# One scan for both channel halves, a product on GpSimd, and a last residual in SBUF, in a Mamba block with a quantized linear layer

## The chip, the cores and the metric

The kernel runs on one core of a Trainium2 chip. The metric is the device time of one execution, in microseconds. TensorE does the matrix products and transposes, VectorE, ScalarE and GpSimd the rest; GpSimd also issues the DMAs that add to their destination, and SyncE's queue (SP) the plain ones.

## The reference, cut to what matters

The input x is 16 sequences of 256 tokens of 128 features. The first layer normalises x, runs a selective scan over it, normalises the sum of residual and output with weights, normalises again and adds to x. The second layer quantizes normalised activations and weights to fp8 values (with one scale over all tokens), multiplies them, normalises, and adds to x.

```python
x_in, z = split(layernorm(x) @ W_in + b_in)          # 256 channels each
x_conv = silu(causal_conv(x_in, 4 taps) + conv_b)
Bm, Cm = split(x_conv @ W_xp + b_xp)                 # 16 states each
delta  = softplus(x_conv @ W_dt + b_dt)
dA  = exp(delta[..., None] * A)
dBx = (delta * x_conv)[..., None] * Bm[:, :, None, :]
h_t = dA_t * h_(t-1) + dBx_t                         # per channel and state
y_t = sum over states of h_t * C_t,  + D_skip * x_conv
out = (y * silu(z)) @ W_out + b_out
x = x + layernorm(block_norm(layernorm(x) + out))
x = x + layernorm(fp8(layernorm(x)) @ fp8(W).T + bias)
```

## The kernel before, in words

The sequences are handled in eight pairs. Channels lie on the partitions in two halves of 128 (h), so that one scan instruction runs over time. A pair has 16 units: eight groups g of two states (s), times the two sequences b of the pair; unit n has g = n // 2 and b = n % 2.

One unit goes through the engines like this. GpSimd lays B's two columns out as diagonal matrices (`diag_b`, line 507), one for each chunk of 128 tokens and state. TensorE multiplies u transposed (`uT`) by them (`drive_unit`, line 1007), which gives u times B with channels on the partitions, in one PSUM bank for each half; two units have banks. ScalarE makes the decays exp(delta A) of a group, first one half, then the other (`exp_decay`, line 750), with buffers for two groups. VectorE scans each half by itself, 512 columns for two states (`scan_half`, line 1224): the first column of every state has a decay of 0, which starts it anew. Two units later TensorE transposes the states back, so that tokens lie on the partitions (`transpose_states`, line 1023). For five groups ScalarE multiplies by C (`scale_c`, line 771) and DMAs issued by GpSimd add the terms in SBUF (`add_terms`, line 523); for the groups 3, 6 and 7 VectorE multiplies and adds (`add_direct`, line 1247). GpSimd sums the parts (`sum_states`, lines 532 and 534) into a tile of its own, ysumT.

Around the units stand the front of the next pair (norm, input products, convolution, silu, delta, u, B and C) and the back of the last one (y, gate, output product, three norms, h2). Each engine has its own instruction stream. In each, the function `slot` runs over the units of a pair, and `steps_at` puts the front and back steps at numbered places between them; the tables POOL_STEPS, ACT_STEPS, PE_STEPS and DVE_STEPS (lines 82 to 90) hold the places. GpSimd and VectorE have two places a unit, TensorE and ScalarE three. So the order on an engine is written by hand, and an engine stands still at the first wait of its stream that isn't met. Waits are on semaphores that count events.

GpSimd makes diagonals three units ahead (LEAD), with four buffers; there are four buffers of states. At the end of the stream for a pair it makes those for the first three units of the next. TensorE waits in `drive_unit` for the diagonals (`diag_ready`) and, for each half, for the scan of the unit two before. VectorE waits in `scan_half` for the decay of its half and the drive of its half.

When a pair's first layer is done its sum x1 is stored by SP to the output (line 455) and stays in x_all. The slots of pairs 1 to 6 run in a hardware loop of two slots each. The tail runs the second layer over the eight groups of 512 tokens once the scale of all tokens is known: ScalarE scales, VectorE and GpSimd round to fp8 values, TensorE multiplies, VectorE takes statistics, ScalarE normalises into `fn` (`last_norm`, line 882), and GpSimd issues a DMA that adds `fn` to the output in DRAM (`add_to_out`, line 636).

Of the kernel before, what the change touches and what calls it, by code (L numbers as in the profile page):

```python
# [47 lines left out]
PAIRS = BATCH // PAIR  # L48
TC = L // P
CH = PAIR * TC  # L50
TOK = PAIR * L
SG = 2
# [13 lines left out]
DIRECTS = 2 * TC * PAIR * len(DIRECT)  # L66
LAG_D = 2
# [72 lines left out]
def build_sandwich(nc, x, W_in, b_in, conv_w, conv_b, W_xp, b_xp, W_dt, b_dt, A_log, D_skip,  # L140
                   W_out, b_out, alpha, beta, ffn_w, ffn_b, out):
    ctx = ExitStack()
    with ctx:
# [51 lines left out]
        pre = sb("pre", [P, HALVES, TOK])  # L195
        xc = sb("xc", [P, 2, HALVES, TOK])
        sz = sb("sz", [P, 2, HALVES, TOK])
        dt_v = sb("dt_v", [P, HALVES, TOK])
        dt_e = sb("dt_e", [P, HALVES, TOK])
# [13 lines left out]
        ysumT = sb("ysumT", [P, CH, DI])  # L213
# [39 lines left out]
        fn = term_flat[:, 0:4 * TOK].rearrange("p (r n) -> p r n", r=4)  # L253
# [107 lines left out]
        x1_stored = sem("x1_stored")  # L361
        stored = [sem("added_%d" % k) for k in range(4)]
# [34 lines left out]
        def f_bank(g):  # L397

            return drive[:, g // 2 % 2, g % 2, :]

# [27 lines left out]
        def _(sp):  # L428
# [22 lines left out]
            with sp.Fori(0, PAIRS // 2) as i:  # L451
                for par in range(2):
                    pr = Pair(i * 2 + par, par)
                    sp.wait_ge(b_sum, nth(pr, 1, 1))
                    sp.dma_start(out_v[:, bass.ds(pr.v * CH, CH), :], x_k[:, bass.ds(pr.v * CH, CH), :]).then_inc(x1_stored, 16)
            sp.wait_ge(x1_stored, 16 * PAIRS)
            for k in range(4):
                sp.wait_ge(stored[k], 16 * PAIRS // 4)
# [1116 lines left out]
```

## Time and profile before

| what | us |
|---|---|
| median of 3 runs | 634.68 (633.74 to 635.59) |
| the profiled execution | 635.3 |
| its span, first to last instruction | 633.6 |
| TensorE busy | 543.9 (86%) |
| VectorE busy | 502.8 (79%) |
| ScalarE busy | 439.8 (69%) |
| GpSimd busy | 299.9 (47%) |
| mean granted TensorE clock, share of full speed | 0.932 |

The busy shares are means over a start of some 33 us, eight pair slots, and an end of some 70 us in which one engine waits for another most of the time. In the profile PE is TensorE, PEld its weight loads, DVE VectorE, ACT ScalarE, POOL GpSimd and SP SyncE; L1007 is line 1007. What an engine does in a slot is read from windows of time within the slots, not from the shares of the whole.

### The profile page before, as it was taken

What the parts mean: (1) busy time and instruction counts of PE and PEld (TensorE: products, weight loads), DVE (VectorE), ACT (ScalarE), POOL (GpSimd) and SP (SyncE); (2) the same over time, 40 slices, a digit from 0 to 9 for tenths busy, and PEclk for the clock granted to TensorE, in tenths of its full rate; (3) what the DMA queues carried; (4) which work ended last, traced back from release to release, by engine and by line L of the source; (5) the groups of instructions that cost most, each with busy time, mean ns of one, the idle gap of its engine ahead of it and who ended that gap; (6) DMA issues with size and microseconds to landing.
All of it is one profiled execution on the core that took longest, in us unless ns stands there. A gap on an engine that the chain in (4) does not pass through costs nothing.

```text
span 633.6 us, 10337 instructions
## 1 busy us (share of the span) xinstructions
PE 543.9 (86%) x2883; PEld 419.9 (66%) x2883; DVE 502.8 (79%) x1007; ACT 439.8 (69%) x884; POOL 299.9 (47%) x332
## 2 busy tenths in 40 slices
PE   6799999998999979998999889998999797861390
PEld 4467686877687857786787758786787576761130
DVE  4456688798988878798879977988979998984692
ACT  3449893989488946987498739894799676802273
POOL 3313262558263825565445716482646465401274
PEclk8979999999999999998999989998999999977555
DMA  7102451154305340346015601533043506520048
GB/s 192 41 1 42 92 103 31 35 100 91 60 18 117 68 85 1 74 80 129 1 34 99 141 12 25 108 74 75 1 96 70 117 1 129 105 51 0 17 42 92
DMA packets 23411, 41.95 MB, mean 66 GB/s; under 512 B 3777, under 2 KB 14145, under 8 KB 23361
## 3 DMA queue, kind: packets, MB, share of 16 engines
q0 software_dynamic: 13440, 35.66, 30.1%
q1 hardware_dynamic: 9920, 5.78, 3.5%
q14 instruction: 38, 0.30, 0.2%
q8 instruction: 13, 0.21, 0.1%
HBM read 3.68 MB, written 4.19 MB: 12 GB/s over the span
## 4 chain that ended last, share of the span: by engine, by line
PE 49%; DVE 16%; issue 13%; POOL 12%; ACT 6%; DMA 1%; DVEq 1%; POOLq 0%; ACTq 0%
PE drive L1007 20%; PE hT L1023 12%; DVE state L1224 6%; PE fbank L966 4%; PE fbank L948 3%; DVE acc_d L1247 3%; POOL u L495 2%; POOL ysumT L534 2%; POOL ysumT L532 2%; ACT decay L750 2%; PE bbank L1041 2%; PE fbank L955 2%; POOL state L631 1%; PE bbank L1033 1%; PE drive L948 1%
## 5 line engine op out<-in xcount | busy, mean ns | idle before, releaser
L1224 DVE TENSOR_TENSOR_SCAN state<-decay,drive 128x512 f32<-128x512 f32 x256 | 297.6, 1203 | 30.3 <-PE drive L1007 23.0
L1007 PE MATMUL drive<-diag,uT 128*128 128x256 f32 x1024 | 248.6, 387 | 0.8 <-DVE uT L1444 0.8
L750 ACT ACTIVATE decay<-delta,a_neg 128x510 f32<-128x510 f32 x256 | 170.7, 731 | 59.9 <-DVE state L1224 56.7
L1007 PEld LDWEIGHTS drive<-diag,uT 128*128 128x128 f32 x1024 | 189.2, 195 | 23.0 <-DVE uT L1444 1.0
L1023 PE MATMUL hT<-ident,state 128*128 128x128 f32 x1024 | 145.5, 281 | 25.2 <-DVE acc_d L1247 19.9
L1023 PEld LDWEIGHTS hT<-ident,state 128*128 128x128 f32 x1024 | 121.8, 145 | 57.2 <-issue 25.6
L507 POOL TENSOR_SCALAR_AFFINE_SELECT diag<-Bt 128x512 f32<-128x512 f32 x128 | 94.6, 743 | 75.4 <-PE drive L1007 62.4
L771 ACT ACTIVATE term<-hT,Ct 128x256 f32<-128x256 f32 x256 | 103.2, 486 | 7.4 <-PE hT L1023 7.3
L523 POOL DMA_DIRECT2D acc<-term x64 | 60.0, 938 | 26.7 <-DMA acc<-term 12.0
L1247 DVE SCALAR_TENSOR_TENSOR acc_d<-hT,Ct,acc_d 128x256 f32<-128x256 f32 x160 | 66.5, 469 | 6.1 <-PE hT L1023 6.0
L948 PE MATMUL fbank<-xnT,w_tap 128*128 128x512 f32 x112 | 51.6, 603 | 0.0
L559 POOL TENSOR_TENSOR bstd<-bvar,half 128x4 f32<-128x4 f32 x8 | 8.3, 1033 | 62.7 <-DVE bvar L1294 62.7
L948 PEld LDWEIGHTS fbank<-xnT,w_tap 128*128 128x128 f32 x112 | 21.7, 194 | 21.9 <-issue 21.0
L479 POOL TENSOR_TENSOR rstd<-var,minus_half 128x4 f32<-128x4 f32 x9 | 9.3, 1034 | 51.4 <-DVE var L1185 51.3
L661 ACT ACTIVATE nrm<-res,bshift,bscale 128x128 f32<-128x128 f32 x32 | 13.1, 481 | 25.9 <-DVE bshift L1278 25.9
L693 ACT ACTIVATE pre<-fbank,in_bias 128x512 f32<-128x512 f32 x14 | 9.6, 689 | 28.1 <-PE fbank L953 28.1
L559 POOL TENSOR_TENSOR bstd<-bvar,minus_half 128x4 f32<-128x4 f32 x16 | 16.5, 1030 | 24.8 <-DVE bvar L1316 14.9
L771 ACT ACTIVATE acc<-hT,Ct 128x256 f32<-128x256 f32 x64 | 25.2, 488 | 2.6 <-PE hT L1023 2.6
L532 POOL TENSOR_TENSOR ysumT<-acc 128x512 f32<-128x512 f32 x14 | 17.9, 1277 | 18.7 <-DVE acc_d L1247 18.7
L966 PE MATMUL fbank<-xc,w_dt 128*128 128x512 f32 x56 | 26.3, 592 | 0.0
L539 POOL TENSOR_TENSOR yv<-yv,sz 128x1024 f32<-128x1024 f32 x7 | 16.5, 2363 | 15.4 <-DVE yv L1253 15.4
L714 ACT ACT_TABLE_LOAD x16 | 20.5, 1283 | 1.1 <-PEq L1563 0.8
(176 smaller groups left out, 612.3 us busy)
## 6 DMA issues: line engine op xcount, KB each, us to landing
acc<-term POOLq DMA_DIRECT2D x64, 512.0 KB, 4.7
out_dram<-x_all SPq DMA_DIRECT2D x8, 256.0 KB, 2.4
out_dram<-term POOLq DMA_DIRECT2D x8, 256.0 KB, 5.4
x_all<-in_L_attn_x_dram SPq DMA_DIRECT2D x2, 256.0 KB, 3.9
state<-in_L_attn_conv_w_dram SPq DMA_DIRECT2D x1, 512.0 KB, 5.8
w_in<-in_L_attn_W_in_dram SPq DMA_DIRECT2D x1, 256.0 KB, 3.9
w_dt<-in_L_attn_W_dt_dram SPq DMA_DIRECT2D x1, 256.0 KB, 4.5
w_out<-in_L_attn_W_out_dram SPq DMA_DIRECT2D x1, 128.0 KB, 4.2
```

Source lines behind the costliest of these rows:

```text
L507: nc.gpsimd.affine_select(out=diag[:, n % DIAGS, :, :, :].rearrange("p c s t -> p (c s) t"), in_=b_cols, compare_op=ALU.is_equal, fill=0.0 ...
L523: pool.dma_start(acc[:, par, b, :, :, :], term[:, j % TERMS, :, :, :], accum_op=ALU.add)\
L532: nc.gpsimd.tensor_tensor(total, acc[:, par, b, :, 0, :], acc[:, par, b, :, 1, :], ALU.add).then_inc(ysum_part, 1)
L559: nc.gpsimd.tensor_tensor(bstd[:, :], bvar[:, :], (half if k == 0 else minus_half)[:, :], ALU.pow)\
L750: last = nc.scalar.activation(decay[:, g % DECAYS, h, :, s, 1:], delta[:, par, h, :, 1:], ACT.Exp, scale=a_neg[:, h, SG * g + s:SG * g + s ...
L771: last = nc.scalar.activation(into, hT[:, c, DI * s:DI * s + DI], ACT.Copy, scale=Ct[:, par, TC * b + c, SG * g + s:SG * g + s + 1])
L948: nc.tensor.matmul(front_bank(pr, k), w_tap[:, tap, P * k:P * k + P], xnT[:, :, tap:tap + L], start=(tap == 0), stop=False)
L966: last = nc.tensor.matmul(front_bank(pr, 4 + m), w_dt[:, h, P * m:P * m + P], xc[:, par, h, :], start=(h == 0), stop=(h == HALVES - 1))
L1007: last = nc.tensor.matmul(dst[:, :, P * c:P * c + P], uT[:, par, TC * b + c, P * h:P * h + P], diag[:, n % DIAGS, c, :, :], start=True, st ...
L1023: last = nc.tensor.transpose(hT[:, c, DI * s + P * h:DI * s + P * h + P], state[:, n % STATES, h, s, P * c:P * c + P], ident[:, :])
L1224: nc.vector.tensor_tensor_scan(state[:, n % STATES, h, :, :].rearrange("p s t -> p (s t)"), decay[:, g % DECAYS, h, b, :, :].rearrange("p ...
L1247: nc.vector.scalar_tensor_tensor(out=a, in0=src, scalar=by, in1=a, op0=ALU.mult, op1=ALU.add)\
```

## The change

For each unit there is one scan of 1024 columns over both halves. The decay tile is laid out with the halves inside the sequence, so that a unit's two halves lie behind each other; the scan waits for both halves' decay and drive, and counts twice on `scan_done`.

For the units 2, 7, 11 and 13 GpSimd makes no diagonals. It multiplies uT by B's columns into a tile `scaled` (two buffers), and TensorE transposes that into the drive banks, eight 128x128 transposes in place of the products.

The sum of states is written into acc in place of ysumT, and TensorE's y transposes read it there. `pre` shares dt_v's memory. The stores of x1 are gone: in the tail groups 0 to 5 are added into x_all by GpSimd's DMAs, group 6 by a GpSimd instruction, and the last group in halves: two chunks by ScalarE and GpSimd, two (whose products go into another bank) by VectorE. SP stores each group when its sum is there, in the order 0 to 6, late half, early half. The step tables have new places.

```diff
+FN = 4
+ADDED = PAIRS - 2
+MUL_U = (2, 7, 11, 13)
...
-POOL_STEPS = dict(front_root=(3,), front_residual=(24,), front_u=(25,), back_gate=(11,), back_affine=(21,),
-                  back_sum=(25,), sum_states=(6,), back_root=(13, 22, 27))
+POOL_STEPS = dict(front_root=(1,), front_residual=(30,), front_u=(25,), back_gate=(10,), back_affine=(20,),
+                  back_sum=(25,), sum_states=(2,), back_root=(15, 20, 25))
...
-                 front_norm=(14,), front_xnT=(23,), front_dt=(29, 30), front_exp=(35,), front_log=(37,),
-                 front_uT=(42, 46), back_norms=(32, 40, 45))
-PE_STEPS = dict(front_in=(0, 6, 15, 21), front_transpose=(23,), front_dt=(24, 28), front_bc=(37,),
-                front_ut=(40, 41), back_y=(12, 14), back_out=(19,), back_transpose=(45,))
-DVE_STEPS = dict(front_stats=(1,), front_shift=(1,), front_low=(19,), front_bc=(25,), front_delta=(24,),
-                 back_y=(8, 9), back_norms=(12, 13, 17, 21, 24, 27, 27), back_amax=(31,))
+                 front_norm=(14,), front_xnT=(23,), front_dt=(27, 30), front_exp=(34,), front_log=(35,),
+                 front_uT=(43, 45), back_norms=(31, 41, 46))
+PE_STEPS = dict(front_in=(0, 4, 16, 21), front_transpose=(23,), front_dt=(24, 28), front_bc=(34,),
+                front_ut=(40, 42), back_y=(12, 14), back_out=(18,), back_transpose=(45,))
+DVE_STEPS = dict(front_stats=(1,), front_shift=(3,), front_low=(19,), front_bc=(25,), front_delta=(22,),
+                 back_y=(7, 8), back_norms=(12, 13, 17, 21, 24, 27, 27), back_amax=(31,))
...
-        decay = sb("decay", [P, DECAYS, HALVES, PAIR, SG, L])
+        decay = sb("decay", [P, DECAYS, PAIR, HALVES, SG, L])
+        scaled = sb("scaled", [P, 2, TC, SG, DI])
...
+            for g in range(PAIRS - 1):
+                if g < ADDED:
+                    sp.wait_ge(added[g % FN], 16 * (g // FN + 1))
+                else:
+                    sp.wait_ge(f_sum, 1)
+                sp.dma_start(out_v[:, CH * g:CH * g + CH, :], x_k[:, CH * g:CH * g + CH, :]).then_inc(stored, 16)
...
+            def scale_u(pr, par, n):
+                g, b, j = n // PAIR, n % PAIR, MUL_U.index(n)
+                pool.wait_ge(bc_ready, nth(pr, 3, 2))
+                pool.wait_ge(uT_ready, nth(pr, 2, 2))
+                old = trailing(pr, par, j, 2, len(MUL_U))
+                if old:
+                    pool.wait_ge(drive_ready, nth(old[0], 2 * UNITS, 2 * MUL_U[old[2]] + 2))
+                u_t = uT[:, par, TC * b:TC * b + TC, :].unsqueeze(2).to_broadcast([P, TC, SG, DI])
+                b_t = Bt[:, par, g, b, :, :].unsqueeze(3).to_broadcast([P, TC, SG, DI])
+                nc.gpsimd.tensor_tensor(scaled[:, j % 2, :, :, :], u_t, b_t, ALU.mult).then_inc(diag_ready, 1)
...
             def diag_b(pr, par, n):
+                if n in MUL_U:
+                    scale_u(pr, par, n)
+                    return
...
-                    total = ysumT[:, TC * b:TC * b + TC, :]
+                    total = acc[:, par, b, :, 0, :]
...
+                if grp.v < ADDED:
+                    pool.dma_start(x_g, fn[:, grp.v % FN, :], accum_op=ALU.add).then_inc(added[grp.v % FN], 16)
+                elif grp.v == ADDED:
+                    nc.gpsimd.tensor_tensor(x_g, x_g, fn[:, grp.v % FN, :], ALU.add).then_inc(f_sum, 1)
+                else:
+                    half_g = x_all[:, TOK * grp.v:TOK * grp.v + TOK // 2]
+                    nc.gpsimd.tensor_tensor(half_g, half_g, fn[:, grp.v % FN, 0:TOK // 2], ALU.add).then_inc(f_sum_early, 1)
...
+                        if n in MUL_U:
+                            for s in range(SG):
+                                last = nc.tensor.transpose(dst[:, s, P * c:P * c + P],
+                                                           scaled[:, MUL_U.index(n) % 2, c, s, P * h:P * h + P], ident[:, :])
+                            continue
...
-            def scan_half(pr, par, n, h):
+            def scan_unit(pr, par, n):
...
-                    dve.wait_ge(decay_ready, nth(pr, UNITS, HALVES * g + h + 1))
-                dve.wait_ge(drive_ready, nth(pr, 2 * UNITS, 2 * n + h + 1))
...
+                    dve.wait_ge(decay_ready, nth(pr, UNITS, HALVES * (g + 1)))
+                dve.wait_ge(drive_ready, nth(pr, 2 * UNITS, 2 * n + 2))
+                nc.vector.tensor_tensor_scan(state[:, n % STATES, :, :, :].rearrange("p h s t -> p (h s t)"),
+                                             decay[:, g % DECAYS, b, :, :, :].rearrange("p h s t -> p (h s t)"),
+                                             drive[:, n % 2, :, :].rearrange("p h t -> p (h t)"), 0.0, ALU.mult, ALU.add).then_inc(scan_done, HALVES)
...
                 for n in range(UNITS):
-                    scan_half(pr, par, n, 0)
+                    scan_unit(pr, par, n)
                     steps_at(pr, par, 2 * n, front, back)
-                    scan_half(pr, par, n, 1)
```

## Rows read from the trace of the kernel before

**Rows 1.** Busy time of each engine in three stretches; instructions in brackets, granted clock behind.
```profile
33.00:97.00 64.00, 61.90 (x309) 47.74 (x310) 45.98 (x62) 49.76 (x96) 21.92 (x27) 0.95 0.33 65
147.70:486.40 338.70, 316.68 (x1723) 250.91 (x1722) 288.23 (x536) 261.29 (x516) 179.03 (x191) 0.98 0.33 67
486.40:550.00 63.60, 52.63 (x324) 45.26 (x324) 59.04 (x109) 47.59 (x102) 36.14 (x39) 1.00 0.40 81
```

**Rows 2.** Groups of instructions: busy us, mean ns of one, idle before.
```profile
L1007 PE MATMUL drive<-diag,uT 128*128 128x256 f32 x1024 | 248.6, 387 | 0.8 <-DVE uT L1444 0.8
L1007 PEld LDWEIGHTS drive<-diag,uT 128*128 128x128 f32 x1024 | 189.2, 195 | 23.0 <-DVE uT L1444 1.0 <-issue 0.5
...
L1023 PEld LDWEIGHTS hT<-ident,state 128*128 128x128 f32 x1024 | 121.8, 145 | 57.2 <-issue 25.6 <-ACT term L771 13.4 <-DVE acc_d L1247 10.4
...
L507 POOL TENSOR_SCALAR_AFFINE_SELECT diag<-Bt 128x512 f32<-128x512 f32 x128 | 94.6, 743 | 75.4 <-PE drive L1007 62.4 <-DVE Ct L1206 13.0
```

**Rows 3.** The chain that ended last, in the middle of a slot: start, us, what.
```profile
340.61 1.73 PE drive L1007 x8
342.33 0.87 PE hT L1023 x8
```

**Rows 4.** Waits of TensorE and VectorE in five slots: us in total, times, longest.
```profile
PE hT L1023 <- DVE acc_d L1247: 7.1, 10, 2.2
...
DVE state L1224 <- PE drive L1007: 6.2, 9, 1.1
DVE shift L1189 <- POOL rstd L479: 5.9, 5, 1.2
```

**Rows 5.** Groups of instructions with two operands in SBUF.
```profile
L495 POOL TENSOR_TENSOR u<-delta,xc 128x1024 f32<-128x1024 f32 x7 | 16.5, 2351 | 6.2 <-DVE delta L1213 6.2
...
L1213 DVE TENSOR_TENSOR delta<-dt_v,dt_e 128x1024 f32<-128x1024 f32 x7 | 8.4, 1203 | 0.2 <-ACT dt_e L731 0.2
...
L1462 DVE TENSOR_TENSOR ysumT<-acc 128x512 f32<-128x512 f32 x2 | 1.4, 688 | 0.0
```

**Rows 6.** Timeline ahead of the first slot, GpSimd and VectorE: start, us, what.
```profile
28.33 1.69 POOL L488 TENSOR_TENSOR xnb<-xn,bout_r 128x512 f32<-128x512 f32 x1
28.83 1.75 DVE L1439 TENSOR_TENSOR delta<-dt_v,dt_e 128x512 f32<-128x512 f32 x1
```

**Rows 7.** Timeline at the end of a slot, ScalarE and GpSimd; in brackets the idle time before.
```profile
360.25 0.57 ACT L736 ACTIVATE uT<-bbank 128x512 f32<-128x512 f32 x1
...
365.26 0.64 POOL L507 TENSOR_SCALAR_AFFINE_SELECT diag<-Bt 128x512 f32<-128x512 f32 x1 [3.06 <-PE drive L1007]
```

**Rows 8.** Timeline of the same slot, VectorE's scans and ScalarE's decay of group 4.
```profile
312.18 5.65 DVE L1224 TENSOR_TENSOR_SCAN state<-decay,drive 128x512 f32<-128x512 f32 x5
...
330.87 4.59 DVE L1224 TENSOR_TENSOR_SCAN state<-decay,drive 128x512 f32<-128x512 f32 x4
...
332.80 1.32 ACT L750 ACTIVATE decay<-delta,a_neg 128x510 f32<-128x510 f32 x2
```

**Rows 9.** The tail: timeline, the adds' and stores' own view, DMA issues to landing.
```profile
618.69 1.51 ACT L882 ACTIVATE term<-drive,fshift,frstd 128x128 f32<-128x128 f32 x4 [0.23 <-DVE fshift L1531]
...
624.80 1.28 POOL L636 DMA_DIRECT2D out_dram<-term  x1 [0.88 <-ACT term L882]
...
DMA to landing us min/median/max: 4.3/5.4/6.3
...
L455 SPq DMA_DIRECT2D out_dram<-x_all x8: 378/379/422, 152.8 to 586.4; - x8
...
acc<-term POOLq DMA_DIRECT2D x64, 512.0 KB, 4.7
out_dram<-x_all SPq DMA_DIRECT2D x8, 256.0 KB, 2.4
```

**Rows 10.** Busy time of each engine around a stretch at lower clock; granted clock behind POOL.
```profile
293.00:294.80 1.80, 0.63 (x4) 0.42 (x4) 1.80 (x5) 0.92 (x3) 1.37 (x2) 1.00 1.08 216
294.80:299.30 4.50, 4.46 (x17) 3.94 (x18) 4.50 (x8) 4.09 (x7) 0.16 (x1) 0.62 0.68 132
```

More of the change, by code:

```diff
@@ L360, in build_sandwich @@
         f_norm = sem("f_norm")
-        x1_stored = sem("x1_stored")
-        stored = [sem("added_%d" % k) for k in range(4)]
+        f_sum = sem("f_sum")
+        f_sum_early = sem("f_sum_early")
+        f_sum_late = sem("f_sum_late")
+        f_late = sem("f_late")
+        added = [sem("added_%d" % k) for k in range(FN)]
+        stored = sem("stored")
         x_v = x.rearrange("b l d -> (b l) d").rearrange("(k p) d -> p k d", p=P)
@@ L449, in _ @@
             sp.dma_start(fb_r[:, :], row(ffn_b)).then_inc(wr_loaded, 16)
[L451 to L458, printed above, removed]
+            for g in range(PAIRS - 1):
[4 more added lines that the diff above has]
+                sp.dma_start(out_v[:, CH * g:CH * g + CH, :], x_k[:, CH * g:CH * g + CH, :]).then_inc(stored, 16)
+            for k, part_done in enumerate((f_sum_late, f_sum_early)):
+                first = CH * (PAIRS - 1) + CH // 2 * (1 - k)
+                sp.wait_ge(part_done, 1)
+                sp.dma_start(out_v[:, first:first + CH // 2, :], x_k[:, first:first + CH // 2, :]).then_inc(stored, 16)
+            sp.wait_ge(stored, 16 * (PAIRS + 1))
         @block.gpsimd
@@ L749, in exp_decay @@
                 for s in range(SG):
-                    last = nc.scalar.activation(decay[:, g % DECAYS, h, :, s, 1:], delta[:, par, h, :, 1:],
+                    last = nc.scalar.activation(decay[:, g % DECAYS, :, h, s, 1:], delta[:, par, h, :, 1:],
                                                 ACT.Exp, scale=a_neg[:, h, SG * g + s:SG * g + s + 1])
@@ L878, in last_norm @@
                 act.wait_ge(f_shift, nth(grp, 1, 1))
-                if grp.after(4):
-                    act.wait_ge(stored[grp.v % 4], 16 * (grp.v // 4))
-                for j in range(CH):
-                    last = nc.scalar.activation(fn[:, grp.v % 4, DM * j:DM * j + DM],
-                                                f_bank(grp.v)[:, DM * j:DM * j + DM],
+                if grp.after(FN):
+                    act.wait_ge(added[grp.v % FN], 16 * (grp.v // FN))
+                for j in range(CH // 2 if is_last(grp) else CH):
+                    last = nc.scalar.activation(fn[:, grp.v % FN, DM * j:DM * j + DM],
+                                                f_chunk(grp.v, j),
                                                 ACT.Identity, bias=fshift[:, par, j:j + 1],
@@ L1547, in _ @@
             in_turn(tail, range(PAIRS + 2))
+            last_par, buf = (PAIRS - 1) % 2, (PAIRS - 1) % FN
+            late = fn[:, buf, TOK // 2:]
+            dve.wait_ge(f_shift, PAIRS)
+            dve.wait_ge(added[buf], 16 * ((PAIRS - 1) // FN))
+            for j in range(CH // 2, CH):
+                nc.vector.tensor_scalar(fn[:, buf, DM * j:DM * j + DM], f_chunk(PAIRS - 1, j),
+                                        frstd[:, last_par, j:j + 1], fshift[:, last_par, j:j + 1], ALU.mult, ALU.add)\
+                    .then_inc(f_late, 1)
+            dve.wait_ge(f_late, CH // 2)
+            x_late = x_all[:, PAIRS * TOK - TOK // 2:PAIRS * TOK]
+            nc.vector.tensor_tensor(x_late, x_late, late, ALU.add).then_inc(f_sum_late, 1)
 _INS = ['L0_attn_x', 'L0_attn_W_in', 'L0_attn_b_in', 'L0_attn_conv_w', 'L0_attn_conv_b', 'L0_attn_W_xp',
```

51 lines of the change are left out of this document (26 added, 25 removed).

## The prediction

> **What bounds the kernel now.** I read the busy time by stretch first. Five pair slots, between two equal events 338.7 us apart, are 67.7 us each; in them TensorE is busy 316.68 us, 63.3 a slot, VectorE 57.6, ScalarE 52.3 and GpSimd 35.8 [rows 1]. TensorE is the bound, with 4.4 us of idle time a slot; VectorE has 10.1. The last slot has no front work, and there VectorE is busy 59.04 us of 63.6 and TensorE 52.63 [rows 1]: VectorE bounds it. The groups of instructions say what TensorE does: the drive passes of line 1007 are its largest group, 248.6 us in the kernel [rows 2]. In the chain of waits the middle of a slot is TensorE without a gap: 1.73 us for a unit's eight drive passes, 0.87 for a unit's eight 128x128 transposes of line 1023 [rows 3]. The waits show what is next: in five slots TensorE waits 7.1 us for VectorE's direct sums; VectorE waits 6.2 us for drives and 5.9 for a root that GpSimd takes at the head of the slot [rows 4].
>
> **The drive of four units.** Units 2, 7, 11 and 13 lose eight passes of 1.73 us together and get eight transposes of the shape of line 1023, 0.87 [rows 3]: 0.86 us a unit, 3.44 a slot. If the weight loads set the pace, the gain would be 8 x (195 - 145) ns = 0.40 us a unit [rows 2]; the 0.87 us for eight is less than eight loads of 145 ns, so they don't for this shape, and I take 0.86. Where TensorE bounds the slot this is on the path.
>
> **The product on GpSimd.** Each of these units drops a selection of 743 ns [rows 2] and adds a multiplication of 1024 columns with two broadcast operands, which no row shows. The nearest row is the plain product of 1024, 2351 ns [rows 5]; the bounds are 1.49 us (two selections, which also read a broadcast operand) and 3.4 (twice the 1.69 us of a sum of 512 that ran against VectorE [rows 6]). I take 2.4. GpSimd gets 4 x (2.4 - 0.74) = 6.6 us more a slot, 42.4 of some 65, and the lead of three units covers it unless its queue is held. That happens at the end of the slot: the product of the next pair's unit 2 waits for uT, which ScalarE ends at 360.82 in the slot read, and behind it stand xnb (moved there), a state add, and the next slot's diagonals, root and state sums. GpSimd used to be idle for 3.06 us there, up to 365.26 [rows 7]; 2.4 us for the product and half of 2.4 for xnb make 3.6, 0.5 more than the gap. The root of the residual's norm, moved ahead of later diagonals, holds only diagonals that are several units early.
>
> **The scan of 1024.** 256 scans of 512 become 128. Runs of four and five take 4.59 and 5.65 us [rows 8], so a pair costs 2.26 to 2.3. Two sums of 512 take 2 x 688 ns, a maximum of 1024 takes 1203 [rows 5]: joining saves 0.17 there, of which scans in a row have part already. I take 2.2 us, 0.09 a unit, 1.4 a slot; bounds 0 and 0.17 a unit. In slots with front work this is on VectorE and off the path; in the last slot it counts, 1.4 us. Against it: a scan can't start on half a drive, 0.86 us later where VectorE waits for drives, 9 times in five slots [rows 4], 1.5 us a slot. And the first half now needs the second half's decay: group 4's was ready at 334.12, where unit 8's first scan, the third of the run from 330.87, began at about 333.1 [rows 8], 1.0 us sooner. Both come out of VectorE's 10.1 us of slack; behind the waiting scan stand norm steps and direct sums, and TensorE waits for those. A drive bank comes free later by half a scan; with two units of banks and 4 us a unit I charge nothing, and it costs up to 1.1 us a unit where VectorE is a whole unit behind.
>
> **The places.** The shift of the front moves behind a direct sum, so that VectorE's wait for the root, 5.9 / 5 = 1.2 us a slot [rows 4], has work in it, ahead of the sums for which TensorE waits. Exponent, logarithm, delta and uT come a step or two sooner; VectorE's first y step now stands ahead of unit 4's scan. I give the places 0.4 us of the 1.2, as VectorE itself is late next; bounds 0 and 1.2.
>
> **The residual and the sums in place.** The stores of x1 leave SP's queue in the slots, and nobody waited for them; state sums written into acc cost the same: nothing, since only the address differs. In the tail six adds into DRAM become adds into SBUF with stores behind them, one sum goes to GpSimd, and the last is split. Before, the last add issues at 624.80 and lands 5.4 us later, at 630.2 (4.3 to 6.3). After, group 5's add issues when its norm ends, at 618.69 + 1.51 = 620.2, and lands by the 4.7 us of the state adds at 624.9; SP then issues four stores of 0.38 us each, and the last lands 2.4 us later, at 628.8, 1.4 sooner [rows 9]. With 6.3 us for the new add it is 0.2 later; with 6.3 for the old one 2.3 sooner. The one sum on GpSimd and the split halves end before that. I take 1.3.
>
> **The sum.** A slot with front work: 3.44 from the drives and 0.4 from the places, less 0.8 for the new waits that reach TensorE, is 3.0 us, 64.7 for the slot. The floors are TensorE at 63.3 - 3.4 = 59.9 and VectorE at 57.6 - 1.4 = 56.2, so TensorE keeps 4.8 us of idle time. Seven such slots (the first, too, has TensorE busy 61.90 us of 64.00 [rows 1]) give 21.0, the last slot 1.4, the tail 1.3: 23.7 us. The profiled execution is 635.3 us, its span 633.6; that gives 611.6, and the median of the runs lies 0.6 below it: **611 us**.
>
> **The rivals.** *Absorbed.* Other waits take the place of TensorE's work, and its idle time has a price: after 1.8 us with 0.63 us of work the granted clock was 0.62 for 4.5 us, 1.00 before it [rows 10], so part of that ran at 1.2 GHz, and 0.38 x 4.5 = 1.7 us were lost. With one more such fall a slot and 0.5 us of new waits a slot gains 0.8: 634.7 - 7 x 0.8 - 2.7 = 626 us. For it: TensorE waits for direct sums already, and VectorE's slack shrinks. Against it: the middle of the slot is full, and that is where units 7, 11 and 13 lie.
> *Slower, by GpSimd's hold on VectorE.* While a sum ran on GpSimd from 28.33 to 30.02, VectorE's maximum of two SBUF operands took 1.75 us from 28.83 [rows 6], against 0.69 for a sum of that shape [rows 5]: it ended 0.56 us after GpSimd's. VectorE thus stands still until GpSimd's instruction ends. The new products last 2.4 us, and the front's shift, the three shifts of the norms and delta are such operations, with the scans queued behind them. Each one caught costs up to 2.4 us: at two a slot, eight slots lose 38 us and the time is 611 + 38 = 649; from 1.25 a slot the gain is gone. Against it: the products stand behind the state sums, ahead of the affine and at the slot's end, where VectorE has scans and sums that read PSUM; I expect one catch in three slots, inside the 0.8. The Trainium skill states such a rule, in "SBUF — State Buffer", section "SBUF: two separate sides": a VectorE instruction with two SBUF inputs and a GpSimd instruction that reads SBUF share a port pair, and the later one waits for the whole of the other. The rows with 1.75 and 0.69 us agree.
> *Not what it says.* The product takes 3.4 us and TensorE waits 1.0 us for it at two units a slot: 14 us back, 625 us.
> *More.* The places close TensorE's idle time to about 2 us, a slot of 62: 634.7 - 7 x 5.7 - 2.7 = 592 us.
>
> **Chances.** The forecast's own case, a gain of 2 to 4.4 us a slot, 601 to 618 us: 0.62. Absorbed, with the product's price, 0.17; more 0.07; slower by GpSimd's hold 0.10; that hold just cancelling the gain 0.04. The range of 598 to 630 holds the first two and the weight loads' bound (0.40 a unit: 7 x 1.84 = 13 us less, 624); outside it lie the other three. Within 0.3% (1.9 us, about what a measurement of this kernel can tell from no change) 0.04, slower 0.10, faster 0.86.
>
> **What would show it.** Right: a quarter of line 1007's passes gone and the new transposes at 0.87 us a unit; slots of 64 to 65 us with TensorE busy near 60; scans of 1024 at 2.2 to 2.3 us; the product at 2.4 us and GpSimd busy 42 us a slot; the last landing a good microsecond sooner behind the last norm. Wrong: shifts or delta of 1 us and more beside the products, TensorE waiting for the product at drives 2 or 7, scans waiting for decays, a granted clock under 0.9 in the slots, or slots still over 67 us though TensorE's work fell.

## The result, and the profile after

The changed kernel takes **628.49 us** (median of 5 runs, 628.1 to 630.12) against 634.68; the ratio is 0.9904, 95% interval [0.9885, 0.9923]. The gain is 6.2 us; the forecast was 23.7. The profiled execution took 628.6 us, its span is 626.8.

A slot ends with VectorE's largest-value instruction (amax_p); the timeline gives the start of each, in us. Slot 1 is the first of the hardware loop; ahead of it lie the start of the kernel and the first slot, pair 0's, which has no back work.

```
end of slot    1      2      3      4      5      6    last slot  last pair's back  span
before      164.1  229.6  298.9  366.1  435.2  502.4     559.2         590.9        633.6
after       158.8  225.0  294.5  360.7  430.1  497.8     556.2         588.0        626.8
```

So 5.3 us came up to the end of slot 1 and 3.9 behind the last pair's back (42.7 to 38.8). The five slots between, forecast to gain 15, went from 338.3 to 339.0, and the last slot, forecast to gain 1.4, lost 1.6.

The 5.3 us lie ahead of slot 1. VectorE takes a mean (`mv`) early in every slot; here are those of the first slot and of slot 1, before and after, and with the latter a delta of the start:

```profile
39.13 0.38 DVE L1183 BATCH_NORM_AGGREGATE mv<-st 128x2 f32<-128x6 f32 x4
...
103.68 0.38 DVE L1183 BATCH_NORM_AGGREGATE mv<-st 128x2 f32<-128x6 f32 x4
```

```profile
28.91 0.68 DVE L1482 TENSOR_TENSOR delta<-dt_v,dt_e 128x512 f32<-128x512 f32 x1
...
37.14 0.38 DVE L1227 BATCH_NORM_AGGREGATE mv<-st 128x2 f32<-128x6 f32 x4 [0.15 <-DVE st L1223]
...
98.24 0.38 DVE L1227 BATCH_NORM_AGGREGATE mv<-st 128x2 f32<-128x6 f32 x4
```

The first slot went from 64.6 to 61.1 us, 3.4 less where 3.0 were forecast, and the start gained 2.0. In the start the product of unit 2 waits for uT, so GpSimd's xnb, which stands behind it, runs at 33.76 and no longer beside this delta, which takes 0.68 us in place of 1.75 [rows 6].

Busy time by stretch, the answer to the last two of [rows 1] (between the same two deltas of VectorE, 339.0 us apart, and the last slot):

```profile
141.00:480.00 339.00, 305.99 (x1723) 236.53 (x1721) 290.03 (x457) 262.42 (x515) 205.63 (x191) 0.98 0.32 63
480.00:543.60 63.60, 52.23 (x312) 44.90 (x311) 58.96 (x84) 45.56 (x96) 40.64 (x39) 0.92 0.38 74
```

TensorE has 10.7 us less to do there and 33.0 us of idle time, 22.0 before. Nobody else has less; GpSimd has 26.6 us more, VectorE 1.8. The groups of instructions (answer to [rows 2, 5, 8]):

```profile
L1047 PE MATMUL drive<-diag,uT 128*128 128x256 f32 x768 | 188.0, 389 | 0.8 <-DVE uT L1487 0.8
L1063 PE MATMUL hT<-ident,state 128*128 128x128 f32 x1024 | 154.2, 286 | 38.0 <-DVE acc_d L1291 25.6 <-ACT term L806 11.1
...
L1044 PE MATMUL drive<-ident,scaled 128*128 128x128 f32 x256 | 34.2, 277 | 0.0
...
L1268 DVE TENSOR_TENSOR_SCAN state<-decay,drive 128x1024 f32<-128x1024 f32 x128 | 291.7, 2281 | 43.1 <-PE drive L1047 20.6 <-ACT decay L785 15.9 <-PE hT L1063 3.9
...
L523 POOL TENSOR_TENSOR scaled<-uT,Bt 128x1024 f32<-128x1024 f32 x32 | 67.5, 2111 | 6.7 <-DVE uT L1487 4.2 <-issue 2.5
```

The parts have nearly the sizes forecast for them: the drive passes lost 60.6 us and the new transposes take 34.2; a scan of 1024 takes 2.28 us (2.2 taken) and the product 2.11 (2.4 taken). The waits in the five slots (answer to [rows 4]):

```profile
DVE state L1268 <- PE drive L1047: 10.3, 11, 3.8
DVE state L1268 <- ACT decay L785: 9.5, 5, 1.9
...
PE hT L1063 <- DVE acc_d L1291: 12.6, 17, 2.7
PE hT L1063 <- ACT term L806: 6.6, 8, 1.0
```

TensorE now waits 12.6 us for VectorE's sums (7.1 before) and the scans wait 9.5 us for decays. The work is gone, and waits stand in its place. The experiments ask which.

### The profile page after: what moved, and what is told of

It is laid out like the page before. It is cut to its first block, busy times and chain, and to the rows that moved or that the text cites. A ratio compares the mean times of both kernels' runs of the same rounds, so it can differ in the third digit from the quotient of the medians.

```text
span 626.8 us, 10142 instructions
## 1 busy us (share of the span) xinstructions
PE 528.6 (84%) x2885; PEld 401.8 (64%) x2885; DVE 504.8 (81%) x882; ACT 440.3 (70%) x882; POOL 337.3 (54%) x332
## 4 chain that ended last, share of the span: by engine, by line
PE 35%; issue 20%; DVE 16%; ACT 14%; POOL 11%; DMA 1%; DVEq 1%; POOLq 0%; ACTq 0%; SPq 0%
PE drive L1047 11%; PE hT L1063 9%; PE fbank L983 8%; DVE acc_d L1291 5%; ACT decay L785 3%; POOL yv L570 3%; ACT term L806 2%; ACT L749 2%; POOL scaled L523 2%; POOL diag L538 2%; ACT nrm L696 2%; DVE state L1268 2%; POOL bstd L590 2%; PE fbank L1009 2%; POOL state L662 1%
## 5 line engine op out<-in xcount | busy, mean ns | idle before, releaser
L1268 DVE TENSOR_TENSOR_SCAN state<-decay,drive 128x1024 f32<-128x1024 f32 x128 | 291.7, 2281 | 43.1 <-PE drive L1047 20.6
L1047 PE MATMUL drive<-diag,uT 128*128 128x256 f32 x768 | 188.0, 389 | 0.8 <-DVE uT L1487 0.8
L1063 PE MATMUL hT<-ident,state 128*128 128x128 f32 x1024 | 154.2, 286 | 38.0 <-DVE acc_d L1291 25.6
L1047 PEld LDWEIGHTS drive<-diag,uT 128*128 128x128 f32 x768 | 143.3, 197 | 17.8 <-DVE uT L1487 1.0
L538 POOL TENSOR_SCALAR_AFFINE_SELECT diag<-Bt 128x512 f32<-128x512 f32 x96 | 70.2, 739 | 31.8 <-DVE Ct L1250 14.2
L554 POOL DMA_DIRECT2D acc<-term x64 | 64.4, 1012 | 18.6 <-ACT term L806 15.3
L523 POOL TENSOR_TENSOR scaled<-uT,Bt 128x1024 f32<-128x1024 f32 x32 | 67.5, 2111 | 6.7 <-DVE uT L1487 4.2
L1044 PE MATMUL drive<-ident,scaled 128*128 128x128 f32 x256 | 34.2, 277 | 0.0
L563 POOL TENSOR_TENSOR acc<-acc 128x512 f32<-128x512 f32 x14 | 17.8, 1271 | 24.7 <-DVE acc_d L1291 24.7
L1044 PEld LDWEIGHTS drive<-ident,scaled 128*128 128x128 f32 x256 | 29.2, 143 | 0.8
```

The source lines that it names most:

```text
L523: nc.gpsimd.tensor_tensor(scaled[:, j % 2, :, :, :], u_t, b_t, ALU.mult).then_inc(diag_ready, 1)
L538: nc.gpsimd.affine_select(out=diag[:, n % DIAGS, :, :, :].rearrange("p c s t -> p (c s) t"), in_=b_cols, compare_op=ALU.is_equal, fill=0.0 ...
L554: pool.dma_start(acc[:, par, b, :, :, :], term[:, j % TERMS, :, :, :], accum_op=ALU.add)\
L1044: last = nc.tensor.transpose(dst[:, s, P * c:P * c + P], scaled[:, MUL_U.index(n) % 2, c, s, P * h:P * h + P], ident[:, :])
L1047: last = nc.tensor.matmul(dst[:, :, P * c:P * c + P], uT[:, par, TC * b + c, P * h:P * h + P], diag[:, n % DIAGS, c, :, :], start=True, st ...
L1063: last = nc.tensor.transpose(hT[:, c, DI * s + P * h:DI * s + P * h + P], state[:, n % STATES, h, s, P * c:P * c + P], ident[:, :])
```

## The experiments

The expectations use names. **TENSORE** is the forecast: TensorE's work is on the path. **HOLD**: GpSimd's product makes VectorE stand. **RING**: the joined scan lengthens the chain that runs from scan over transposes and decays to the next scan. **VECTORE**: VectorE's work and its round trips to the other engines set the slot. **BACKEDGE**: the return to the head of the hardware loop costs time. The kernel before ran beside each and gave 634.6 to 634.8 us every time. Step places, scans and products are combined in several ways; "old places" are the four step tables of before.

**The tail alone** (halves, old places, no product).

```diff
-MUL_U = (2, 7, 11, 13)
+MUL_U = ()
...
-                nc.vector.tensor_tensor_scan(state[:, n % STATES, :, :, :]...).then_inc(scan_done, HALVES)
+                nc.vector.tensor_tensor_scan(state[:, n % STATES, h, :, :]...).then_inc(scan_done, 1)
```

> The changed kernel with its tail and its sums in place alone: the drives, the scans of 512 and the step tables are those of before. Theory VECTORE (VectorE's own work and its round trips set a slot; TensorE's, ScalarE's and GpSimd's work counts in part): slots as before, only the tail is shorter, by the 42.7 - 38.8 = 3.8 us that the two traces differ by behind the last slot: 630 to 632 us. My forecast's term for this part was 1.3 us: 633.4. If the state sums in place cost GpSimd or TensorE something: over 634.

629.89 us (628.72 to 632.19), ratio 0.9907 [0.9876, 0.9938]. The tail alone gives 4.7 us: within the intervals it is the whole gain of the change.

**Tail and product** (the same, with MUL_U as in the change).

> As the kernel with the tail alone, and u times B by GpSimd for four units of sixteen (eight transposes in place of eight passes); scans of 512 and the step tables as before. Theory VECTORE: of 27.5 us of TensorE's work a quarter counts (7.2 us in the run with the cheap drives), less 2.8 us for the product on GpSimd: 4 us below the tail alone, 626 to 628 us. TENSORE (the forecast's rule: that work is on the path in full): 24 us below it, 607. If the old places suit the product badly: level with the tail alone, 631.

630.18 us (628.66 to 636.11), ratio 0.994 [0.9913, 0.9967]. The product gives nothing here. Slots of 65.2 and 71.5 us alternate (67.2 and 69.3 before): what the short ones gain the long ones lose. The timeline of a long one shows two VectorE operations that last until a GpSimd instruction beside them ends:

```profile
266.92 2.56 DVE L1322 SCALAR_TENSOR_TENSOR bshift<-bmv,bscale 128x4 f32<-128x4 f32 x1
...
267.22 2.22 POOL L523 TENSOR_TENSOR scaled<-uT,Bt 128x1024 f32<-128x1024 f32 x1
...
272.86 1.27 POOL L578 TENSOR_TENSOR nrm<-nrm,beta_r 128x512 f32<-128x512 f32 x1
...
273.19 1.48 DVE L1239 TENSOR_SCALAR dt_e<-dt_v 128x1024 f32<-128x1024 f32 x1
```

The shift, 0.16 us in the short slots, ends at 269.48, with the product (269.44), though by the trace it began 0.30 us ahead of it. dt_e, 0.68 us elsewhere, stands beside GpSimd's multiplication of the norm, which ends at 274.13; the product is over by then.

**Tail and join** (scan of 1024, old places, no product).

```diff
-MUL_U = (2, 7, 11, 13)
+MUL_U = ()
...
-POOL_STEPS = dict(front_root=(1,), front_residual=(30,), ...
+POOL_STEPS = dict(front_root=(3,), front_residual=(24,), ...
```

> As the kernel with the tail alone, and one scan of 1024 for a unit's two halves; drives and step tables as before. Theory VECTORE with the round trip as the price of the join (a scan can't start on half a drive, and the first half waits for the second half's decay): slower than the tail alone, by up to the 18.6 us that the places were worth: 640 to 650 us. Forecast's rule (1.4 us a slot out of slack, 1.4 us gained in the last): 629 to 630.

648.16 us (647.58 to 648.41), ratio 1.0199 [1.017, 1.0228]: joining costs 18.3 us at the old places.

**The change at the old places** (the four tables alone put back).

> The changed kernel with the step tables of the kernel before. RING: the places shorten the head of the slot for VectorE and ScalarE's stretch (table loads and norms), so without them 628 + 5 to 15 us, 633 to 643. TENSORE: 628 to 632, since the places were worth 0.4 us a slot in the forecast. HOLD: the products fall elsewhere, either way by some us.

647.1 us (646.01 to 649.38), ratio 1.0206 [1.0177, 1.0234]. The places are worth 18.6 us to the joined scan; I had given them 0.4 a slot.

**The change without the product** (MUL_U empty, everything else in place).

> The changed kernel with no unit multiplied by GpSimd: all 16 units get diagonals and drive products on TensorE. RING: TensorE has slack, so 628 us within 3. TENSORE: 0.86 us back for 4 units in 8 slots, about 652 us (645 to 655). HOLD: the products are gone and so is the hold, 608 to 622 us.

634.78 us (633.91 to 636.63), ratio 1.0011 [0.9996, 1.0025]. Here the product is worth 6.3 us.

**The change without the join**, in two forms: the two scans back to back, and with a step between them as before.

```diff
-                    scan_unit(pr, par, n)
+                    scan_half(pr, par, n, 0)
                     steps_at(pr, par, 2 * n, front, back)
+                    scan_half(pr, par, n, 1)
```

> The changed kernel with each half scanned by itself again (two scans of 512 in a row, each waiting for its own half's decay and drive); all else as changed. Theory RING: a slot is set by a ring of ScalarE's gap-free stretch (from the decay of group 2, which waits for unit 1's scan, to the second decay of group 4) and VectorE's run from unit 8 to the next unit 1; a joined scan hands over half a scan (1.1 us) later at both places, so undoing it gains up to 2.2 us a slot: about 615 us (612 to 622). Rival TENSORE (TensorE sets the slot, and the join gave back what the product gained): 606 to 610 us. Rival HOLD (GpSimd's products hold VectorE's two-operand instructions and give the gain back): 628 us, no change.

> The changed kernel with its scans as two of 512 again, with a step of the table between them as before (product, tail and new places stay). Theory JOIN-COSTS (a scan that must wait for both halves' drives and decays is the loss, which the new places only repair): below 628.5, 620 to 627. Rival, PLACES-FIT-THE-JOIN (the new places are right only for the scan of 1024): over 628.5, 630 to 637, like the run with the halves back to back (636.4).

Back to back 636.4 us (634.0 to 642.59), ratio 1.0044 [1.001, 1.0077]; with the step between 639.87 (639.79 to 640.1), ratio 1.0083 [1.0066, 1.01]. So the new places cost the scans of 512 9.7 us (639.87 against 630.18), and the join takes 11.4 back. All with the tail, in us:

```
                          no product   product
two scans, old places       629.9       630.2
one scan,  old places       648.2       647.1
two scans, new places         -         639.9
one scan,  new places       634.8       628.5
```

The parts don't add up: join and places each lose alone, and together with the product they come out 1.4 us ahead of the tail alone, with ranges that overlap. (The empty place wasn't run.)

**TensorE's saving without the product.** In the kernel before, four units' drives become transposes of the identity, with a selection of four columns on GpSimd; those drives are left out.

```diff
+                        if n in CHEAP:
+                            for s in range(SG):
+                                last = nc.tensor.transpose(dst[:, s, P * c:P * c + P], ident[:, :], ident[:, :])
+                            continue
```

> The kernel before with the drive of units 2, 7, 11 and 13 replaced by eight transposes of the identity and their selections by one of four columns: TensorE's work falls as in the change (0.86 us a unit) and GpSimd gets nothing to do for it. The drive of these units is left out, so the output is another. RING: 634.7 us less 0 to 4. TENSORE: about 611 us. HOLD says the same as TENSORE here, since nothing is added on GpSimd.

627.51 us (626.28 to 629.51), ratio 0.9885 [0.9868, 0.9902]: 7.25 us of the 27.5 that the forecast's term (8 x 3.44) takes away.

**Less work on VectorE** in the kernel before: block statistics of 32 of 128 columns, the largest value of 32 of 512; the others are left out.

```diff
-    last = nc.vector.bn_stats(bst[:, j, :], src(j))
+    last = nc.vector.bn_stats(bst[:, j, :], src(j)[:, 0:32])
```

> The kernel before with less work on VectorE and none moved: the block statistics of the norms read 32 of 128 columns (16 instructions a slot, some 0.1 us each) and the largest magnitude 32 of 512 (0.6 us), so the norms' numbers are others. VectorE loses some 2.2 us a slot, about 16 us in all. Theory VECTORE (VectorE's own work and its round trips through other engines set the slot, so its idle time is not slack): 618 to 625 us. Rival TENSORE: 632 to 635 us, as VectorE has 10 us of idle time a slot. Rival SCALARE (ScalarE's gap-free stretch sets the slot): 630 to 635.

622.82 us (621.95 to 623.84), ratio 0.9812 [0.9787, 0.9837]: 12.0 us of the 16.2 removed. Side by side, the five slots of before, with cheap drives, and with less VectorE work:

```profile
164.10:502.40 338.30, 315.58 (x1720) 250.21 (x1719) 288.18 (x536) 261.27 (x515) 179.00 (x190) 0.98 0.33 67
```

```profile
163.10:497.50 334.40, 301.40 (x1720) 236.00 (x1719) 287.57 (x536) 260.19 (x515) 170.29 (x190) 0.98 0.35 67
```

```profile
163.00:492.60 329.60, 311.23 (x1719) 245.40 (x1718) 278.38 (x536) 260.50 (x515) 179.23 (x190) 0.99 0.34 68
```

TensorE loses 14.2 us and the slots 3.9 (27%). VectorE loses 9.8 and the slots 8.7 (89%). Both shares hold falls of TensorE's clock as well. Its granted clock falls to 0.50, the lower of its two levels (1.2 GHz), four times in these slots of the kernel before, three times with cheap drives and once with less VectorE work. What one fall does is seen in the run of the tail alone with the loop written out, described below:

```profile
422.00:424.00 2.00, 2.00 (x6) 1.56 (x6) 2.00 (x5) 1.83 (x3) 0.00 (x0) 0.50 0.85 168
```

```profile
429.32 1.70 DVE L1291 SCALAR_TENSOR_TENSOR acc_d<-hT,Ct,acc_d 128x256 f32<-128x256 f32 x4 [1.70 <-PE hT L1063]
```

TensorE had been busy 2.26 of the four us ahead of it. Eight drive passes then take 3.47 us in place of 1.89, VectorE waits 1.70 us behind them, and that slot lasts 66.9 us where its neighbours last 65.2 to 65.6. In the kernel before, the two slots of 67.2 us lie behind such falls and the slot of 65.5 doesn't, so 3.4 of the 8.7 us are the clock's; whether the lighter VectorE spares the falls isn't shown. In the slot of 65.5, free of a fall and of the loop's return, 1.9 us less VectorE work gives 1.0 (64.5) and 2.6 us less TensorE work gives 0.3 (65.2).

**ScalarE without its table loads** in the kernel before (identity in place of silu, which is left out).

> The kernel before without the two table loads of a slot on ScalarE (1.28 us each) and with the identity in place of silu in the slots, so xc and z are others. SCALARE: 2.6 us a slot in seven slots, 615 to 619 us. VECTORE: VectorE's scan of unit 8 waits for a decay that stands behind the loads, so part of it, 626 to 632. TENSORE: 634 to 635.

631.02 us (628.76 to 631.43), ratio 0.994 [0.9919, 0.9962]: 3.8 us of the 18 removed. In the profiled execution the two slots of 67.2 us have no fall of the clock ahead of them and last 65.3, as the slot of 65.5 does (65.3); ScalarE isn't the bound either.

**A small product** in the changed kernel: 32 of 1024 columns, the others zero.

> The changed kernel with GpSimd's product cut to 8 of 256 columns of each row (32 of 1024), the rest of the tile left at zero, so the drive of four units is another. TensorE's work, the order and the waits stay. HOLD: GpSimd's 2.1 us a product and its hold on VectorE's two-operand instructions go, and with them 8 us or more: 612 to 620 us. VECTORE: the holds seen are 1 us a slot (a tensor_scalar of four columns that took 0.96 us, a minimum of 1024 that took 1.1 against 0.68), some of it on VectorE's path: 622 to 628 us. TENSORE: 628.

625.67 us (622.9 to 628.18), ratio 0.9858 [0.9814, 0.9902]. GpSimd's 1.7 us a product are worth 2.8 us in all. HOLD is real, but small in this kernel.

**The loop written out.** The slots of 69 us are those behind a return to the loop's head. There VectorE stands, before as after:

```profile
229.57 0.67 DVE L1345 TENSOR_REDUCE amax_p<-h 128x512 f32 x1
233.50 2.33 DVE L1224 TENSOR_TENSOR_SCAN state<-decay,drive 128x512 f32<-128x512 f32 x2 [3.26 <-PE hT L1023]
```

```profile
360.68 0.67 DVE L1389 TENSOR_REDUCE amax_p<-h 128x512 f32 x1
...
365.19 2.29 DVE L1268 TENSOR_TENSOR_SCAN state<-decay,drive 128x1024 f32<-128x1024 f32 x1 [3.84 <-PE drive L1047]
```

The wait is put down to a drive that ended at 359.7. The edit, and the changed kernel with it:

```diff
-            with dve.Fori(0, (PAIRS - 2) // 2) as i:
+            for i in range((PAIRS - 2) // 2):
```

> The changed kernel with the hardware loop of two slots written out (six slots, on the four compute engines). Theory BACKEDGE: VectorE stands still 3.8 us at each back edge of the loop, before the first scan of the slot, and the slots that begin there are 69.4 us against 66.2; two back edges, the loop's entry and its end: 619 to 623 us. If those 3 us are absorbed as TensorE's were: 626 to 629.

620.27 us (619.61 to 624.99), ratio 0.9794 [0.975, 0.9837], 8.2 us less. The same place in its timeline has no gap:

```profile
357.18 0.67 DVE L1389 TENSOR_REDUCE amax_p<-h 128x1 f32<-128x512 f32 x1
...
357.77 2.27 DVE L1268 TENSOR_TENSOR_SCAN state<-decay,drive 128x1024 f32<-128x1024 f32 x1
```

> The kernel before with its loop over pairs of slots written out. Theory BACKEDGE (each return to the head of the loop stalls the engines, 2 to 3 us where VectorE is last): the slots of 69.2 us become 67.2 and less, 3 of them: 626 to 629 us. If the back edge costs only the changed kernel something, since there the scan waits for both halves: 633 to 635.

> The tail alone, with the loop written out. Both theories: the 624.6 us of the unrolled kernel before less the tail's 4 to 5 us: 619 to 621. It is the base for the run with the product and for the changed kernel unrolled (620.3).

> Tail and product on the scans of 512 and the step tables of before, with the loop written out. In the looped kernel of these parts slots of 65.2 and 71.5 us alternate; in the long ones the trace shows 3.4 us of VectorE waiting at the loop's head, and two VectorE operations on SBUF that run beside a GpSimd product and take 2.56 us instead of 0.16 and 1.48 instead of 0.68. Theory BACKEDGE (the product does save 2 us a slot; the return to the loop's head delays the step so that the product falls on VectorE's operations): all slots 65.2, two or three times 6.3 us less than 630.2: 611 to 618. Rival, the product saves nothing: level with tail alone, unrolled, 619 to 621.

> As the run before it in this call, with the loop written out. If the join is what holds a slot of the unrolled changed kernel at 65.9 us: below 620.3, 612 to 618. If the join pays its way there: 621 to 627.

The kernel before unrolled: 624.59 us (624.39 to 626.22), ratio 0.9837 [0.9806, 0.9868]. The tail alone unrolled: 620.69 (620.44 to 621.07), ratio 0.9778 [0.9762, 0.9795]. Tail and product: 625.44 (624.29 to 627.28), ratio 0.9853 [0.9826, 0.9879]. The change without the join: 626.19 (624.31 to 628.64), ratio 0.9879 [0.9847, 0.9912]. The loop costs before and after alike, so it doesn't tell the two apart; my expectation that the product would show its gain without the loop missed. It costs 4.8 us there (625.44 against 620.69), and the join, with the product and the new places, gains 5.9 (626.19 against 620.27). The groups of VectorE in the run of tail and product say where the 4.8 come from: this shift and dt_e last 1.36 and 1.14 us in the mean.

```profile
L1322 DVE SCALAR_TENSOR_TENSOR bshift<-bmv,bscale 128x4 f32<-128x4 f32 x8 | 10.9, 1359 | 0.3
...
L1239 DVE TENSOR_SCALAR dt_e<-dt_v 128x1024 f32<-128x1024 f32 x7 | 8.0, 1143 | 0.0
```

With the tail alone they last 0.16 and 0.68: 8 x 1.20 + 7 x 0.46 = 12.8 us of hold, 9.6 beside products and 3.2 beside the multiplication of the norm.

**The forecast's term by itself**: the tail alone unrolled, with the cheap drives. Neither the product nor the loop is in the way.

> The tail alone with the loop written out (620.7 us), and four units' drives of sixteen as transposes of the identity, with a small selection on GpSimd in place of the diagonals: TensorE's saving of the change without the product, its hold and the loop's return. It leaves four units' drives out. TENSORE (the forecast's term of 3.44 us a slot, on the path in full): 24 us less, 597. VECTORE (a slot is VectorE's 57.7 us of work and its round trips, so a quarter counts, as in the looped kernel): 612 to 616. Level with 620.7 if TensorE's work is no part of the path at all.

615.67 us (615.15 to 616.52), ratio 0.9704 [0.9679, 0.9729]: 5.0 us of 27.5. Five slots without and with the cheap drives, and VectorE's largest waits in them:

```profile
163.30:491.60 328.30, 310.05 (x1719) 245.94 (x1718) 288.56 (x536) 261.65 (x516) 178.62 (x190) 0.99 0.33 65
```

```profile
DVE res L1332 <- PE bbank L1081: 8.8, 5, 1.8
DVE bshift L1322 <- POOL bstd L590: 5.8, 5, 1.2
DVE state L1268 <- PE drive L1047: 5.8, 5, 1.2
DVE shift L1233 <- POOL rstd L495: 5.8, 5, 1.2
```

```profile
161.50:486.80 325.30, 295.17 (x1720) 231.99 (x1719) 288.04 (x537) 260.88 (x515) 170.35 (x190) 1.00 0.35 66
```

```profile
DVE res L1343 <- PE bbank L1092: 8.8, 5, 1.8
DVE bshift L1333 <- POOL bstd L597: 5.8, 5, 1.2
DVE state L1279 <- PE drive L1058: 5.8, 5, 1.2
DVE shift L1244 <- POOL rstd L497: 5.8, 5, 1.2
```

TensorE lost 14.9 us and the slots 3.0, and not one of VectorE's waits moved by 0.1 us. Of the 3.0, 1.7 are the fall of the clock shown above, which the run with cheap drives doesn't have; a slot without one goes from 65.25 to 64.98. The rest of the saving stands in TensorE's own waits, without and with the cheap drives:

```profile
PE hT L1063 <- DVE acc_d L1291: 5.2, 11, 1.0
PE fbank L1025 <- POOL u L511: 3.6, 5, 1.0
PE hT L1063 <- ACT term L806: 2.9, 5, 0.6
```

```profile
PE hT L1074 <- DVE acc_d L1302: 9.4, 11, 1.1
PE fbank L1032 <- POOL u L513: 7.2, 5, 1.7
PE hT L1074 <- ACT term L813: 6.8, 15, 0.6
```

These three grew by 11.7 us: behind the relieved drives TensorE waits for VectorE's direct sums, for u from GpSimd, or for ScalarE's terms. Of VectorE's four waits, two (rstd, bstd) are round trips: VectorE hands GpSimd a variance and waits for the root. The other two (drive, bbank) end in a stretch of 17 us, 303.8 to 320.6 in the slot read, in which TensorE waits 0.2 us. There VectorE waits for TensorE's work, but unit 2's drive lies ahead of it and unit 7's behind both waits, so the cheap drives don't shorten it. A relief within that stretch wasn't run.

**Less work on VectorE, in the changed kernel.**

> The changed kernel with the block's statistics taken over 32 of 128 columns and the largest value over 32 of 512: 16 us less work on VectorE, the rest of those columns left out. In the kernel before it gave 12.0 of 16.2 us. VECTORE: 10 to 16 us below 628.5, 612 to 619, a greater share than before since TensorE has less to do. If TensorE, ScalarE or GpSimd set the changed kernel's slot: 624 to 628.

627.58 us (625.46 to 629.37), ratio 0.9898 [0.9858, 0.9937]: 0.9 us of 16. VECTORE missed. In the five slots VectorE lost 10.0 us (290.0 to 280.1), the slots 0.3 (slot 2 went from 66.2 to 65.5, those behind a return from 69.4 to 70.1 and 70.4), and its waits took all of it:

```profile
DVE state L1268 <- PE drive L1047: 15.7, 13, 4.4
DVE state L1268 <- ACT decay L785: 11.5, 5, 2.3
DVE acc_d L1291 <- PE hT L1063: 10.9, 8, 2.3
```

These three and the scan's wait for old states were 28.1 us in the changed kernel (10.3, 9.5, 4.4, 3.9); the first three alone are 38.1 here. In the changed kernel VectorE's own work isn't what sets the slot.

## Why the prediction was wrong

**The step that failed** is in the sum: "3.44 from the drives", seven times, with floors of "59.9" for TensorE and "57.6 - 1.4 = 56.2" for VectorE. Behind it stands the first part's reading of [rows 1], that TensorE with 63.3 us busy in a slot of 67.7 is the bound and VectorE's 10.1 us idle are slack. The saving isn't on the path where the four units lie. With TensorE relieved by 3.0 us a slot and neither product nor loop in the way, a slot goes from 65.25 to 64.98 us, and 11.7 of the 14.9 us come back as TensorE's waits for sums, u and terms. Nor is VectorE's floor its busy time: those 65.0 us are 57.6 of work and 7.4 of idle time, of which 5.2 are the four waits above. With VectorE relieved, the slots free of a fall and a return are 64.5. So relieving either engine ends within half a microsecond of the other, where I had 7.1 between them (63.3 and 56.2). Which engine sets the 64.5 isn't shown; no run relieved both in the kernel before.

**The mean slot hid the second term.** The five slots of before were 65.5 to 69.3 us. The two of 69 us lie behind the loop's return; the unrolled tail has 65.2 to 65.6 in four of five. My "64.7" for a slot is nearly what the cheap drives reach (65.0), but the distance to 67.7 was mostly the loop's (the kernel before unrolled has 66.0 in the mean of the five), and part of the rest the clock's; a shorter drive doesn't touch the loop's. The wait was in the trace of before, 3.26 us at 233.50, put down to TensorE; I didn't look at what stood there. The Trainium skill, in "Runtime: NRT & Kernel Launch", section "Instruction fetch mechanics", says that a taken branch to a target outside the fetched pages must wait for a DMA of instructions. The trace agrees so far: in the gap of the changed kernel the queue for instructions moved a packet,

```profile
q14 instruction: 1, 0.01, 1.2%
```

in the 1.7 us from 361.3, one of 35 in the whole execution; that VectorE waited for this very packet isn't shown.

**The drive.** Right in size (0.87 us for eight transposes in the chain) and nearly right in TensorE's work: the two groups lost 26.4 us of 27.5, though the transposes of states took 8.7 more (145.5 to 154.2). Wrong in worth: 5.0 to 7.25 us by itself, of 27.5. More of it is paid in the first slot, where VectorE is busy 45.98 of 64.00 us [rows 1]: 62.0 to 62.4 us in four runs with shorter drives and two scans at the old places, 63.2 to 64.6 in five without.

**The product.** 2.11 us, below the 2.4 taken; TensorE never waits for it in the five slots. The *hold* on VectorE, which I gave one catch in three slots, comes in every slot, with other operations than I named first. Groups before and after:

```profile
L1195 DVE TENSOR_SCALAR dt_e<-dt_v 128x1024 f32<-128x1024 f32 x7 | 4.8, 683 | 0.0
...
L1299 DVE TENSOR_SCALAR bstd<-bstd 128x4 f32<-128x4 f32 x8 | 1.3, 161 | 1.2 <-POOL bstd L559 1.2
```

```profile
L1239 DVE TENSOR_SCALAR dt_e<-dt_v 128x1024 f32<-128x1024 f32 x7 | 7.6, 1092 | 0.0
...
L1343 DVE TENSOR_SCALAR bstd<-bstd 128x4 f32<-128x4 f32 x8 | 7.2, 900 | 1.2 <-POOL bstd L590 1.2
```

That is 7 x 0.41 + 8 x 0.74 = 8.8 us of VectorE's time, about 1.1 a slot: bstd stands beside the product, dt_e beside GpSimd's multiplication of the norm. With the small product both are back at 0.16 and 0.68, and the kernel gains 2.8 us. So the rival's mechanism is there, at 2.8 us of its price of 38; in the start the product even freed a delta of VectorE's.

**The scan of 1024.** Its instruction costs 2.28 us where I took 2.2, 5.9 us less for VectorE in the kernel (297.6 to 291.7) where I had 0.09 a unit, 11.5. That its waits "come out of VectorE's 10.1 us of slack" failed: the join costs 18.3 us at the old places. The gain in the last slot was a loss of 1.6: with two scans it is 56.8 us at the old places and 58.3 at the new ones, and there the join changes nothing (58.4): the places took it.

**The places.** Given 0.4 us a slot. They are worth 18.6 to the joined scan and cost 9.7 with two scans: they are no term of their own, they fit one form of the scan.

**The tail.** Forecast 1.3; 3.9 by the traces and by the two unrolled kernels (624.59 and 620.69), 4.7 by the looped pair. The busy shares of the DMA engines in 40 slices of 0.4 us, from 618 in the trace of before and from 612 in that of after, show what I left out:

```profile
DMA  9800998999999999999999999999300000000000
```

```profile
DMA  7019993199799999999999999999999999600000
```

They fall idle at some 629.5 and 625.8, that is 38.6 and 37.8 us behind the last pair's back: 0.8 sooner, somewhat less than the 1.4 that I had worked out. But the span ends 4.1 us after that in the one, whose last transfer is an add into DRAM, and 1.0 in the other, whose last is a plain store. Nothing in my term stood for the time between the last transfer and the end; what it is made of isn't shown.

**The rivals.** *Absorbed* (626 us) is nearest in time, and its words hold: other waits took the place of TensorE's work. Its mechanism, one more fall of the clock a slot, doesn't: the five slots have four falls before and five after, and a mean of 0.98 in both. **Still open** is which limit sets the changed kernel's slot of 66 us: less VectorE work doesn't shorten it, and TensorE has 6.6 us idle in it. Scans wait for drives and decays while ScalarE's decays wait for scans, which points to the decays' two buffers; more buffers weren't tried.

## What to carry to other kernels

A saving counts only where its engine is on the path: look at what the engine waits for right behind the relieved instructions, since that wait can take the saving. The busy time of the next engine isn't its floor: waits that keep their length when another engine is relieved belong to it. Look at single slots, not at their mean: a loop's return or a fall of the clock may be in it. Here the order tables fitted one form of the kernel, so the change of form and its new order were one term, which couldn't be priced by its parts.

## What the runs showed that I had not expected

Returning to the head of the hardware loop left VectorE idle for 3.3 to 3.9 us, twice in the five slots; writing the loop out gained 8.2 us in the changed kernel and 10.0 in the one before, more than the whole change. The changed kernel unrolled (620.27 us) and the tail alone unrolled (620.69) are the fastest that compute everything, level with each other.

A VectorE instruction on 128x4 elements, 0.16 us by itself, took 2.56 us beside a GpSimd product: what the hold costs is set by GpSimd's instruction, not by VectorE's. The rule of the Trainium skill that the prediction cites, in "SBUF — State Buffer", section "SBUF: two separate sides", counts in it, besides two SBUF inputs, VectorE's modes that use both ports; dt_e and bstd, which have one SBUF input and were held too, fit that part of it, though no run here shows in which mode they ran.
